# Products of zeros in TensorE's waits, some of them on quarters of the array, in an 8-core retention and expert kernel

### What does this kernel compute?

```python
def reference(x, WQ, WK, WV, WO, gamma, beta, router_w, router_bias, up_proj, gate_proj, down_proj, sh_gate, sh_up, sh_down):
    # x: (16, 256, 128) f32; 16 heads of 8; 16 experts of 64, two for each token, and one shared of 128
    x = x + layernorm(attn(layernorm(x)))
    x = x + layernorm(moe(layernorm(x)))
    return x

def attn(x):
    Q, K, V = xpos(x @ WQ), xpos(x @ WK), x @ WV        # by head
    R = ((Q @ K.T) * decay_mask) @ V                    # by head, no softmax
    return group_norm(R, gamma, beta) @ WO

def moe(x):
    combine = two best experts of (x @ router_w.T + router_bias), softmax of the two
    hidden = silu(x @ gate_proj) * (x @ up_proj)        # by expert
    out = sum over experts of combine * (hidden @ down_proj)
    return out + (silu(x @ sh_gate.T) * (x @ sh_up.T)) @ sh_down.T
```

### What does the change do?

Four of the six full products at the start are replaced by one `warm_rows` (four products, each with 32 rows of weights, each into another bank) and one `warm_columns` (four products, each with 32 columns of weights, each into another 32 partitions of one bank). Four full products into bank_m, behind the wait for wo_sb, stand ahead of turn_q. After project_out.0.1 one of eight full products goes, and two pairs of `warm_rows` and `warm_columns` are put ahead of the seven left; these row products alternate between two row groups and two banks. All are 128 columns of zeros wide in the moving operand.

```diff
--- before.py
+++ after.py
@@ -75,10 +75,10 @@
 
 STAGES = dict(
     pe="""
-        warm.0 warm.0 warm.0 warm.0 warm.0 warm.0 centre_wk centre_wv project.0.0 centre_wq project_v.0 project.0.1
+        warm.0 warm.0 warm_rows.0 warm_columns.0 centre_wk centre_wv project.0.0 centre_wq project_v.0 project.0.1
         project_v.1 project.1.0 sum_kv prefix.0.0.0 prefix.0.0.1 project.1.1 prefix.0.1.0 centre_wo prefix.0.1.1
-        turn_q prefix.1.0.0 prefix.1.0.1 prefix.1.1.0 turn_ret.0.0 inter project_out.0.0 prefix.1.1.1 turn_ret.0.1
-        warm.1 warm.1 project_out.0.1 warm.1 warm.1 warm.1 warm.1 warm.1 warm.1 warm.1 warm.1 turn_xm.0.0 turn_xm.0.1
+        warm.2 warm.2 warm.2 warm.2 turn_q prefix.1.0.0 prefix.1.0.1 prefix.1.1.0 turn_ret.0.0 inter project_out.0.0 prefix.1.1.1 turn_ret.0.1
+        warm.1 warm.1 project_out.0.1 warm_rows.1 warm_columns.1 warm_rows.1 warm_columns.1 warm.1 warm.1 warm.1 warm.1 warm.1 warm.1 warm.1 turn_xm.0.0 turn_xm.0.1
         warm.1 warm.1 warm.1 route.0 turn_ret.1.0 gate.0.0 turn_ret.1.1 up.0.0 up.0.1 gate.0.1 gate.0.2
         project_out.1.0 project_out.1.1 up.0.2 gate.0.3 up.0.3 turn_comb.0 gate.0.4 gate.0.5 up.0.4 down.0.0.0
         spread.0.0 up.0.5 gate.0.6 turn_xm.1.0 spread.0.1 down.0.0.1 turn_xm.1.1 gate.0.7 spread.0.2 gate.0.8 up.0.6
@@ -409,10 +409,33 @@
             def warm(later):
 
                 pe.wait_ge(sems["zero_ready"], 1)
+                if later == 1:
+                    pe.wait_ge(sems["inter_sb"], 1)
+                if later == 2:
+                    pe.wait_ge(sems["wo_sb"], 1)
+                dst = (state[1][:, 512:], bank_q, bank_m)[later]
+                mm(dst[:, 0:P], zeros[:, 0:P], zeros[:, 0:P], start=True, stop=True)
+
+            def warm_rows(later):
+
+                pe.wait_ge(sems["zero_ready"], 1)
+                if later:
+                    pe.wait_ge(sems["inter_sb"], 1)
+                    pe.wait_ge(sems["retn_done"], R)
+                banks = (bank_q, bank_k, bank_q, bank_k) if later else (state[0][:, 0:512], state[0][:, 512:], state[1][:, 0:512], bank_k)
+                for g in range(4):
+                    first_row = 32 * (g % 2 if later else g)
+                    rows = slice(first_row, first_row + 32)
+                    mm(banks[g][:, 0:P], zeros[rows, 0:P], zeros[rows, 0:P], start=True, stop=True)
+
+            def warm_columns(later):
+
+                pe.wait_ge(sems["zero_ready"], 1)
                 if later:
                     pe.wait_ge(sems["inter_sb"], 1)
                 dst = bank_q if later else state[1][:, 512:]
-                mm(dst[:, 0:P], zeros[:, 0:P], zeros[:, 0:P], start=True, stop=True)
+                for g in range(4):
+                    mm(dst[32 * g:32 * g + 32, 0:P], zeros[:, 0:32], zeros[:, 0:P], start=True, stop=True)
 
             def centre_wk():
                 pe.wait_ge(sems["ld_first"], 16)
@@ -602,7 +625,7 @@
                    start=(n == 0 and (alone or r == 0)), stop=(n == UNITS - 1 and (alone or r == R - 1))
                    ).then_inc(sems[f"down_ps{r}"], 1)
 
-            run(dict(warm=warm, centre_wk=centre_wk, centre_wv=centre_wv, centre_wq=centre_wq,
+            run(dict(warm=warm, warm_rows=warm_rows, warm_columns=warm_columns, centre_wk=centre_wk, centre_wv=centre_wv, centre_wq=centre_wq,
                      project=project, project_v=project_v, prefix=prefix, sum_kv=sum_kv, turn_q=turn_q, inter=inter, sum_heads=sum_heads,
                       centre_wo=centre_wo, turn_ret=turn_ret, project_out=project_out, turn_xm=turn_xm,
                      route=route, turn_comb=turn_comb, gate=gate, up=up, spread=spread, down=down), STAGES["pe"])
```

### What did one profiled run look like?

The page is one execution under the profiler, slowest core; times in us unless marked ns, Lnnn a source line. Parts: engine busy times, 40 slices in busy tenths (PEclk is TensorE's granted clock), DMA queues, the critical chain, the costliest instruction groups (busy, mean ns, idle before and its releaser), DMA issues.

```text
span 61.0 us, 1153 instructions; the slowest of 8 cores (57.6 to 61.0 us)
## 1 busy us (share of the span) xinstructions
PE 52.1 (85%) x324; PEld 45.7 (75%) x324; DVE 38.6 (63%) x125; ACT 31.6 (52%) x99; POOL 37.7 (62%) x65
## 2 busy tenths in 40 slices
PE   2989999999399999139999999999999999999400
PEld 2978799653242679039999998999999999999300
DVE  0346998959998999999452184638031546095950
ACT  4501141634523988919282598939764557674200
POOL 5895509999999921940006158895867867975000
PEclk9999999999999999995555699999999999999999
DMA  0888989700000000000000000000000000000022
GB/s 0 181 227 201 262 282 293 263 15 0 0 0 0 0 5 11 0 0 5 0 0 0 0 0 0 0 5 11 0 0 0 0 0 0 0 0 11 0 86 86
DMA packets 1158, 2.97 MB, mean 49 GB/s; under 512 B 128, under 2 KB 384, under 8 KB 1152
## 3 DMA queue, kind: packets, MB, share of 16 engines
q1 hardware_dynamic: 1152, 2.89, 16.9%
HBM read 2.63 MB, written 0.26 MB: 47 GB/s over the span
## 4 chain that ended last, share of the span: by engine, by line
PE 58%; DVE 23%; DMA 6%; issue 6%; DVEq 1%; SPq 1%; ACT 0%
PE state L601 7%; DMA second<-in_second 6%; DVE qs L874 5%; PE state L533 4%; PE state L534 4%; PE state L535 4%; PE state L590 3%; PE bank_v L601 3%; DVE ret_sb L888 3%; PE state L466 3%; PE bank_q L533 2%; PE bank_m L601 2%; PE bank_q L535 2%; PE bank_q L534 2%; PE bank_v L456 2%
## 5 line engine op out<-in xcount | busy, mean ns | idle before, releaser
L742 ACT ACTIVATE cbc<-state 128x256 f32<-128x256 f32 x16 | 6.1, 383 | 5.6 <-PE state L590 5.6
L767 POOL TENSOR_TENSOR kv<-qk,v 128x512 f32<-128x512 f32 x7 | 7.3, 1065 | 2.2 <-ACT v L639 2.2
L466 PE MATMUL state<-kv,upto_now 128*128 128x512 f32 x16 | 7.7, 593 | 0.0
L1147 POOL TENSOR_TENSOR hid<-part,cbc 128x256 f32<-128x256 f32 x8 | 5.8, 732 | 1.8 <-DVE part L983 0.9
L1147 POOL TENSOR_TENSOR part<-sil,cbc 128x256 f32<-128x256 f32 x8 | 5.8, 733 | 1.6 <-ACT cbc L742 1.0
L533 PE MATMUL state<-xm_hi,w_up 128*128 128x256 f32 x18 | 6.3, 347 | 0.0
L983 DVE TENSOR_TENSOR hid<-state,part 128x256 f32<-128x256 f32 x8 | 3.2, 421 | 4.7 <-PE state L535 3.0
L601 PE MATMUL state<-w_down,hid 128*128 128x128 f32 x36 | 5.8, 278 | 0.0
L534 PE MATMUL state<-xm_hi,w_up 128*128 128x256 f32 x18 | 5.4, 302 | 0.0
L590 PE MATMUL state<-comb_t,sel 128*128 128x256 f32 x16 | 5.4, 337 | 0.0
L535 PE MATMUL state<-xm_lo,w_up 128*128 128x256 f32 x18 | 5.3, 297 | 0.0
(11 more groups left out here) (191 smaller groups left out, 162.2 us busy)
## 6 DMA issues: line engine op xcount, KB each, us to landing
g_in<-in_gates SPq DMA_DIRECT2D x1, 584.0 KB, 8.0
u_in<-in_ups SPq DMA_DIRECT2D x1, 576.0 KB, 9.0
w_down<-in_downs SPq DMA_DIRECT2D x1, 576.0 KB, 9.9
third<-in_third SPq DMA_DIRECT2D x1, 320.0 KB, 5.6
second<-in_second SPq DMA_DIRECT2D x1, 257.0 KB, 3.9
first<-in_first SPq DMA_DIRECT2D x1, 256.0 KB, 2.8
result<-x SPq DMA_DIRECT2D x2, 128.0 KB, 1.7
```

Source lines behind the costliest of these rows:

```text
L466: mm(state[r][:, half(h)], upto_now[:, :], kv[b][r][h][:, :], start=True, stop=True).then_inc(sems["pre_ps"], 1)
L767: return engine.tensor_tensor(kv[b][r][h][:, :].rearrange("p (h v u) -> p h v u", v=DH, u=DH), k.unsqueeze(2).broadcast_to([P, HH, DH, DH] ...
L1147: tt(dst[:, :], other[:, :], cbc[n - 1][:, :], ALU.mult).then_inc(weight_used(b, n)[0], 1)
```

### How fast was the old version?

| | us |
|---|---|
| median of 3 timed runs | 63.43 |
| lowest and highest of them | 62.62, 64.58 |
| span of the profiled execution, slowest core (core 2) | 61.0 |
| spans of all cores in it | 57.6 to 61.0 |
| TensorE idle before turn_q, and its start (core 2) | 1.05, 16.46 |
| TensorE idle before turn_xm.0.0, and its start (core 2) | 2.30, 26.86 |
| the same on core 5 | 2.30, 26.06 |
| TensorE busy, of the span | 52.1 (85%) |

### What did the forecast say?

VectorE sets the order around the change; the clock fall behind TensorE's xm wait costs most. 63.43 - 2.6 for the fall + 0.2 for late starts gives 61.0, put at 61.2 us for a core still falling; range 59.9 to 63.7.

### Faster or slower?

Change in run time: -4.2%.

The changed kernel took 60.50 us median (60.10 to 61.11, four runs), the kernel before 63.61 us beside it (62.62 to 64.58). The ratio is 0.958, with a 95% interval of 0.946 to 0.970: faster by about 4%. The ratio leaves out executions that were slow in one half of the chip's cores or over 1.5% above the fastest of their kernel; the medians and ranges are of all.

The account below looks back on a forecast made before the run.

Parts of the forecast that it names:

- the cost of this wait: TensorE's 2.30 us wait before xm: cost comes behind it, as the clock falls from 2.4 to 1.2 GHz.
- The size of the fall, 2.6 us: Behind the xm wait: core 2 ends at 61.0, core 5 at 57.6; of 3.4 us the fall costs about 2.6.
- the 0.8 us that lay between them already: Before the clock falls: core 5 starts turn_xm 0.8 us earlier than core 2, so this is not the fall's cost.
- The time of the quarters, 1.5 to 2.2 us for sixteen, if they overlap: In the wait before xm: sixteen overlapping partial products take 1.5 to 2.2 us, filling most of 2.30 us.
- The idle time left, forecast under 1 us: In the wait before xm: under 1 us stays idle after the fill, and the clock should hold on most cores.
- The cost of late starts, 0.2 us: Real products behind the added zeros start late; 0.2 us added to the forecast time.
- the 0.2 us added on top for a core that might still fall: Slowest of eight cores is timed; one whose clock still falls takes most gain, so 61.2 instead of 61.0 us.
- The way to a slower time: Strongest opposite case, at start and xm wait: about 65 us; slower by over 2% given 0.14.
- quarters that run one after another: Slower case, wait before xm: quarters run serially at 0.24 us each, so sixteen last 3.9 us.
- a late start behind them: Slower case: serial quarters delay turn_xm by about 1.4 us and, at the start, first weights by about 1 us.
- a quarter-full array that does not hold the clock: Slower case, wait before xm: work on a quarter of the array does not hold TensorE's clock; no separate size.

### Why was the prediction right?

**What bounded the kernel.** TensorE waits 2.30 us for xm, the normed rows of block 0. The prediction said that the cost of this wait is not the wait but the clock behind it. That is the main cause of the measured gain: with zeros added in that wait alone the kernel took 60.48 us against 62.88, as fast as with the whole change (60.50), and with everything of the change but that it took 62.99 and its clock fell on all eight cores. The granted clock behind the wait was 0.50 to 0.61 from 27 to 32 us on the slowest core before, and is 1.00 on every core after. The page "TensorE: Matmul & The Clock Gate" of the Trainium skill, in its part on the clock gate, says that the engine's clock is gated down to 1.2 GHz after idle time and comes back to 2.4 GHz after sustained work. By that rule, the trace before agrees: half speed behind the gap, and then full speed again from 34.5 us, after some 7 us of products. All eight cores had that gap, of 2.29 to 2.32 us, and the clock fell on six; why two were spared is not shown.

**The size of the fall, 2.6 us.** The prediction read it from two cores of one trace, one that kept its clock and one that lost it, less the 0.8 us that lay between them already. From the start of the transpose of xm to the end of the span the slowest core took 61.0 - 26.86 = 34.1 us before and 58.4 - 26.73 = 31.7 us after: 2.5 us. The experiment on the wait alone gained 62.88 - 60.48 = 2.4 us, the whole change 63.61 - 60.50 = 3.1 us by medians. The kernel before itself gave medians of 63.61 and of 62.8 to 62.9 in different sets of runs, and this makes up the 0.7 us between the two gains.

**The time of the quarters, 1.5 to 2.2 us for sixteen, if they overlap.** They took 2.0 us: four row products in 0.64 us, four column products in 0.36 us, where one full product takes 0.24. The idle time left, forecast under 1 us, is 0.33 to 0.35 us, and the clock held on all eight cores, not only on most. In "TensorEngine Tiling (Array Packing)", under Key Properties, the Trainium skill says that tiles run independently of each other and that a change of tiling mode drains the engine. The trace agrees with the first: two row products start 0.01 us apart. It fits the second, without showing a drain: the step from the first pair of rows to the next is 0.21 us where later pairs follow every 0.11, and the step on to the columns is 0.20.

**The cost of late starts, 0.2 us.** The prediction added this for real products that zeros in front of them would delay. The term was too large. At none of the three places where zeros stand does the real product start later by more than 0.01 us, slowest core against slowest core: 4.26 us against 4.25 for the first, 16.32 against 16.46 for the transpose of the queries, 26.73 against 26.86 for that of xm. With the 0.2 us added on top for a core that might still fall, it makes up 0.4 of the 0.7 us between forecast (61.2) and measurement (60.5). No core fell: in all four runs the mean clocks are 0.983 and above. The rest of the 0.7 us is less than the spread of the runs, and no cause is shown for it.

**The way to a slower time.** The prediction gave a chance to about 65 us, on three legs: quarters that run one after another, a late start behind them, and a quarter-full array that does not hold the clock. The trace refutes the first two. The second was also priced too low at the start of the kernel: six full products took 2.93 us there, 0.49 each and not 0.24, so eight in series in place of four would have come some 1.8 us late (an estimate: 4 times 0.49, less 0.15 us of idle time), not 1. The third holds for a quarter that is always the same, only not for this change. With fifteen products on the same 32 rows in the wait, one after another, TensorE was on one core busy without a gap from 22.04 us until xm came, its clock still fell before 25 us, and it fell on all eight cores. The kernel took 63.26 us against 62.81 (ratio 1.007, interval 1.002 to 1.012). On that core there was no idle time, so by the rule of the Trainium skill above the clock would have held; the trace shows that it fell, and the measurement decides. The change has sets of quarters on different parts of the array and full products instead, and either kind alone in their place held the clock (60.61 and 60.97 us). The prediction asked for little idle time, and idle time alone is not the measure.

**What the quarters bring.** Nothing that these runs could tell from full products: with eight full ones in their place the kernel took 60.97 us (60.19 to 61.48) and kept its clock on all cores of the traced run; one core of another run had a mean clock of 0.971, and it is not known why. Quarters alone, three sets of rows and five of columns, did as well: 60.61 us.

### What carries over to other kernels?

Where a trace shows a wait of TensorE and then products at half rate, price the wait by what follows it, from a core that kept its clock beside one that lost it, and fill it until the real work comes. The slowest core sets the time: in one run with eleven full products in the wait, where the kernel before has eight, seven cores kept their clock, one did not, and the kernel took 63.38 us, no less than before. Fill with full products, or with parts that run side by side; products on the same 32 rows, one after another, kept the engine busy here and still lost the clock. Fill only the waits behind which the trace shows the clock falling, for two of the three places changed here, before the transpose of the queries and at the start, made no difference that was measured.

### What was not expected of the hardware?

The clock fell from 2.4 to 1.2 GHz with TensorE 100% busy: on one core it was busy for all of the 1.50 us from 25.0 to 26.5 us, with 0.50 granted, on products with 32 of 128 rows of weights. Which property of these products lets the clock fall is open, and whether sets of rows or of columns would do alone was not tried. Nor did the length of the idle time decide: of eight cores with 2.30 us, two kept their clock, and one lost it behind 1.13 us in the kernel with eleven full products. And the fall comes behind the wait, not in it: in the kernel before core 2 was granted 1.00 until 27.5 us, 0.6 us after TensorE had work again, and core 0 until 28.0 us, 1.4 us after.
